# Three-head transformer layer of a graph network: heads centred in the weights, normalisation redistributed over VectorE, ScalarE and GpSimd

## What was changed

- The value weights and the skip weights of all three heads are multiplied by a centring matrix, where before only those of the first head were. Each head also gets two more value columns (`DX = D + 2`), which carry means of the gamma-scaled terms. The scalings of the first two norms add a bias made from them (`shift`), which keeps the next head's sum centred, so the separate means and centrings of the second and third norm are gone; only the last norm keeps its own.
- GpSimd loses its multiplications by gamma and its additions. VectorE takes them (`times_gamma`, `add_next`), on whole groups.
- The scaling by the reciprocal root of the first three norms goes from VectorE, one instruction over the group, to ScalarE, one instruction for each of 20 tiles, in three portions (`scale`).
- `weigh` runs two pairs ahead in three buffers, not one ahead in two. The one-hots move to the end of a step.
- `keep_busy` issues 2 and 1 matmuls in place of 3 and 3.
- The weights' small tiles now lie inside `hot`.

```diff
...
     nc, a, sb, sem, ps = k.nc, k.a, k.sb, k.sem, k.ps
-    HD = H * D
+    DX = D + 2
+    HD = H * DX
     Q = 4
     QUADS, PAIRS = TILES // Q, TILES // 2
     GT = 20
     GP, NG = GT // 2, TILES // GT
     UT = 10
     UP, NU = UT // 2, TILES // UT
-    RQ, VP, XG = 3, 16, 5
-    LB = 14
-    CHAIN = LB + GP + 1
+    RQ, VP, VR, XG = 3, 16, 3, 5
+    LB = 15
+    CHAIN = LB + GP
...
-        vw = sb(ctx, "vw", [K, 2, 2, HD])
+        vw = sb(ctx, "vw", [K, VR, 2, HD])
...
+        right = flat[:, 808:808 + H * DX].rearrange("p (h w) -> p h w", w=DX)
+        centring = flat[:, 1008:1008 + D]
...
-        PIECES = {"mean": {1: 3, 2: 9, 3: 14}, "centre": {1: 4, 2: 10, 3: 16}, "square": {0: -1, 1: 4, 2: 10, 3: 16},
-                  "variance": {0: 0, 1: 6, 2: 11, 3: 17}, "scale": {0: 1, 1: 7, 2: 12, 3: 18}}
+        PIECES = {"square": {0: -1, 1: 3, 2: 7, 3: 13}, "variance": {0: 0, 1: 4, 2: 8, 3: 16}, "gamma": {0: 0, 1: 4, 2: 9},
+                  "polish": {0: 1, 1: 5, 2: 9, 3: 18}, "scale": {0: 1, 1: 5, 2: 9}, "next": {0: 3, 1: 7, 2: 11}, "mean": {3: 12}, "centre": {3: 13}}
 
         def due(what, st):
 
             return [(g, i) for i, at in PIECES[what].items() for g, rest in [divmod(st - CHAIN - at, GP)] if rest == 0 and 0 <= g < NG]
-        centred, squared, summed, normed = ([x_ for st in range(STEPS) for x_ in due(what, st)] for what in ("centre", "square", "variance", "scale"))
-        norms = [x_ for x_ in normed if x_[1] < H]
-        scaled = norms
+        squared, summed, polished, added = ([x_ for st in range(STEPS) for x_ in due(what, st)] for what in ("square", "variance", "polish", "next"))
+        ready = [x_ for x_ in polished if x_[1] < H]
...
-                def scale_and_add(g, i):
-                    c, t = cen[:, g % 2, :, :], sq[:, g % 2, :, :]
-                    n = norms.index((g, i)) + 1
-                    pool.wait_ge(s_norm, n)
-                    pool.tensor_tensor(c, c, wide(gamma[:, i, :].unsqueeze(1), [S, GT, D]), ALU.mult).then_inc(s_gam, 1)
-                    pool.wait_ge(s_gam, scaled.index((g, i)) + 1)
-                    if i < H - 1:
-                        pool.tensor_tensor(t, c, o[:, g % 2, :, (i + 1) * D:(i + 2) * D], ALU.add).then_inc(s_next, 1)
-                        if i == H - 2:
-                            pool.wait_ge(s_next, scaled.index((g, i)) + 1)
-                            pool.sem_inc(s_oused, 1)
-                    else:
-                        pool.tensor_tensor(c, c, wide(beta[:, :].unsqueeze(1), [S, GT, D]), ALU.add).then_inc(s_next, 1)
                 for q in range(RQ):
                     gather(q)
                 for st in range(STEPS):
                     if st % 2 == 0 and st // 2 + RQ < QUADS:
                         gather(st // 2 + RQ)
-                    for g, i in due("scale", st):
-                        if i < H:
-                            scale_and_add(g, i)
...
+                pe.matmul(pD[0:D, 0:2], centring[:, :], gcol[:, :], start=True, stop=True).then_inc(s_fold, 1)
+                pe.wait_ge(s_c, 2)
+                pe.matmul(pD[0:D, 2:4], centring[:, :], both[:, :], start=True, stop=True).then_inc(s_fold, 1)
                 for i in range(H):
                     pe.matmul(pY[0][0:F3, 0, i * W:(i + 1) * W], wk[:, i, :], wq[:, i, :], start=True, stop=True)
-                    if i:
-                        pe.transpose(pY[1][0:F3, 0, i * D:(i + 1) * D], nat[:, i, 0:F3], k.ident[0:D, 0:D])
-                        ins = pe.transpose(pO[0:W, i * D:(i + 1) * D], nat[:, i, F3:F3 + W], k.ident[0:D, 0:D])
-                    else:
-                        pe.wait_ge(s_c, 1)
-                        pe.matmul(pY[1][0:F3, 0, 0:D], nat[:, 0, 0:F3], centring[:, :], start=True, stop=True)
-                        pe.matmul(pO[0:W, 0:D], nat[:, 0, F3:F3 + W], centring[:, :], start=True, stop=True)
+                pe.wait_ge(s_c, 3)
+                for i in range(H):
+                    pe.matmul(pY[1][0:F3, 0, i * DX:(i + 1) * DX], nat[:, i, 0:F3], right[:, i, :], start=True, stop=True)
+                    ins = pe.matmul(pO[0:W, i * DX:(i + 1) * DX], nat[:, i, F3:F3 + W], right[:, i, :], start=True, stop=True)
                 ins.then_inc(s_fold, 1)
                 pe.wait_ge(s_one, 2)
-                pe.wait_ge(s_c, 4)
+                pe.wait_ge(s_c, 6)
...
-                    keep_busy(pe, pY[p % 2][:, 0, :], busy, 3)
+                    keep_busy(pe, pY[p % 2][:, 0, :], busy, 2)
...
-                    keep_busy(pe, pO[:, :], busy, 3)
+                    keep_busy(pe, pO[:, :], busy, 1)
...
+                def scale(g, i, first, last):
+
+                    b = g % 2
+                    act.wait_ge(s_ready, ready.index((g, i)) + 1)
+                    for u in range(first, last):
+                        one = cen[:, b, u, :]
+                        if i < H - 1:
+                            ins = act.activation(one, one, ACT.Identity, bias=shift[:, b, u:u + 1], scale=rstd[:, b, u:u + 1])
+                        else:
+                            ins = act.activation(one, one, ACT.Copy, scale=rstd[:, b, u:u + 1])
+                    if last == GT:
+                        ins.then_inc(s_norm, 1)
...
+                    for c, i in due("scale", st - 1):
+                        scale(c, i, 7, 14)
                     if n == 0 and 1 <= g <= NG:
                         exps(g - 1)
...
+                    for c, i in due("scale", st):
+                        scale(c, i, 0, 7)
+                    for c, i in due("scale", st - 1):
+                        scale(c, i, 14, GT)
+                    for c, i in due("polish", st):
+                        if i == H:
+                            store(c)
...
+                for i in range(2):
+                    dve.tensor_tensor(both[:, i:i + 1], gcol[:, 0:1], pD[0:D, 1:2], ALU.mult)
+                    dve.tensor_scalar(right[:, i, D:D + 1], pD[0:D, i:i + 1], 1.0 / D, None, ALU.mult)
+                ins = dve.tensor_tensor(nat[:, 1:H, F3 + D], nat[:, 1:H, F3 + D], bcol[:, :], ALU.add)
+                ins.then_inc(s_c, 1)
...
-                    if p >= 2:
-                        dve.wait_ge(s_O, p - 1)
+                    if p >= VR:
+                        dve.wait_ge(s_O, p - VR + 1)
                     for i in range(2):
-                        ins = dve.tensor_tensor(vw[:, p % 2, i, :].rearrange("e (i d) -> e i d", i=H), value[:, p % VP, i, :].rearrange("e (i d) -> e i d", i=H),
-                                                wide(alpha[:, g % 2, :, t + i].unsqueeze(2), [K, H, D]), ALU.mult)
+                        ins = dve.tensor_tensor(vw[:, p % VR, i, :].rearrange("e (i d) -> e i d", i=H), value[:, p % VP, i, :].rearrange("e (i d) -> e i d", i=H),
+                                                wide(alpha[:, g % 2, :, t + i].unsqueeze(2), [K, H, DX]), ALU.mult)
                     ins.then_inc(s_vw, 1)
...
-                def means(g, i):
-                    b = g % 2
-                    cur = sq[:, b, :, :]
-                    dve.wait_ge(s_next, scaled.index((g, i - 1)) + 1)
-                    if i == H:
-                        link(dve.scalar_tensor_tensor(cur, cen[:, b, :, :], 0.0, xg[:, g % XG, :, 0:D], ALU.max, ALU.add))
-                        dve.sem_inc(s_res, 1)
-                    link(dve.tensor_reduce(mean[:, b, :], cur, AX.X, ALU.add))
-                    link(dve.tensor_scalar(mean[:, b, :], mean[:, b, :], 1.0 / D, None, ALU.mult))
-
-                def centre(g, i):
-                    b = g % 2
-                    dve.tensor_tensor(cen[:, b, :, :], sq[:, b, :, :], wide(mean[:, b, :].unsqueeze(2), [S, GT, D]), ALU.subtract).then_inc(s_cen, 1)
...
+                def times_gamma(g, i):
+                    b = g % 2
+                    if i == 0 and g >= 2:
+                        dve.wait_ge(s_out, 16 * (g - 1))
+                    cur = cen[:, b, :, :] if i else o[:, b, :, 0:D]
+                    dve.tensor_tensor(cen[:, b, :, :], cur, wide(gamma[:, i, :].unsqueeze(1), [S, GT, D]), ALU.mult).then_inc(s_gam, 1)
+
+                def polish(g, i):
+
                     b = g % 2
                     v_, r, t = ssq[:, b, :], rstd[:, b, :], tmp[:, b, :]
                     dve.wait_ge(s_rstd, summed.index((g, i)) + 1)
                     link(dve.tensor_tensor(t, r, r, ALU.mult))
                     link(dve.tensor_tensor(t, t, v_, ALU.mult))
                     link(dve.tensor_scalar(t, t, -0.5, 1.5, ALU.mult, ALU.add))
+                    if i == H - 1:
+                        dve.tensor_tensor(r, r, t, ALU.mult).then_inc(s_ready, 1)
+                        return
                     link(dve.tensor_tensor(r, r, t, ALU.mult))
-                    if i == 0 and g >= 2:
-                        dve.wait_ge(s_out, 16 * (g - 1))
-                    cur = cen[:, b, :, :] if i else o[:, b, :, 0:D]
-                    done = s_norm if i < H else s_y
```

(129 more changed lines are left out.)

3 lines of the change are left out of this document (2 added, 1 removed).

## The program it belongs to

```python
def _transformer_conv(x, src, dst, edge_attr, Wq, bq, Wk, bk, Wv, bv, We, Wskip, bskip):
    q = x @ Wq.T + bq ; k = x @ Wk.T + bk ; v = x @ Wv.T + bv
    e = edge_attr @ We.T
    ke = k[src] + e
    logits = jnp.sum(q[dst] * ke, axis=-1) / jnp.sqrt(jnp.float32(d))
    m = jax.ops.segment_max(logits, dst, num_segments=n)
    ex = jnp.exp(logits - m[dst])
    den = jax.ops.segment_sum(ex, dst, num_segments=n)
    msg = (v[src] + e) * (ex / den[dst])[:, None]
    return jax.ops.segment_sum(msg, dst, num_segments=n) + x @ Wskip.T + bskip

def _layer_norm(h, g, b):
    mu = jnp.mean(h, axis=-1, keepdims=True)
    var = jnp.mean(jnp.square(h - mu), axis=-1, keepdims=True)
    return (h - mu) * jax.lax.rsqrt(var + EPS) * g + b

s = 0
for i in range(3):
    s = _layer_norm(s + _transformer_conv(X, ..., i), gamma[i], beta[i])
x = _layernorm(x + relu(s))
```

## The kernel as it stood

| | us |
|---|---|
| median of 3 executions | 5166.49 |
| lowest, highest | 5119.02, 5178.64 |
| the profiled execution, its own time | 5141.17 |
| span of its records | 5136.0 |

### Its profile

How to read it: one execution, slowest core, us unless ns; L and a number is a source line. 1 busy time by engine, 2 the same in 40 slices (tenths; PEclk the granted TensorE clock), 3 DMA queues, 4 the chain that set the end, 5 groups by cost and what they waited for, 6 DMA issues and landing times. The chain is left out here.

```text
span 5136.0 us, 76413 instructions
## 1 busy us (share of the span) xinstructions
PE 4126.2 (80%) x21755; PEld 3257.5 (63%) x21755; DVE 3674.1 (72%) x10208; ACT 1499.5 (29%) x3557; POOL 3119.0 (61%) x2805
## 2 busy tenths in 40 slices
PE   7937999989999799999477777497777877778772
PEld 4526889878888667777466776365555555555551
DVE  7864444467777647777577778368888888888887
ACT  0001111111111147777233333233333322333221
POOL 0016777766666557777577777356666665666643
PEclk9965555555555579999655555698888988888885
DMA  4032333433333335444333333221111111111100
GB/s 106 0 112 67 89 86 87 88 73 80 78 80 77 68 82 115 113 113 114 75 92 97 93 98 80 55 45 41 31 42 41 38 42 29 43 40 38 42 13 17
DMA packets 776406, 349.12 MB, mean 68 GB/s; under 512 B 664079, under 2 KB 723179, under 8 KB 773639
## 3 DMA queue, kind: packets, MB, share of 16 engines
q1 hardware_dynamic: 441027, 197.74, 15.7%
q0 software_dynamic: 82112, 84.18, 7.4%
q10 hardware_dynamic: 253000, 64.01, 5.7%
HBM read 255.81 MB, written 89.86 MB: 67 GB/s over the span
## 5 line engine op out<-in xcount | busy, mean ns | idle before, releaser
L1111 POOL DMA_INDIRECT rows<-scaled,w_src x1000 | 955.2, 955 | 407.7 <-issue 300.4
L1697 POOL DMA_INDIRECT rows<-x,w_src x500 | 565.2, 1130 | 191.2 <-issue 151.4
L2050 POOL DMA_INDIRECT rows<-x,w_src x500 | 556.7, 1113 | 143.1 <-issue 142.5
L1435 POOL DMA_INDIRECT rows<-x,w_src x500 | 475.7, 951 | 209.1 <-issue 123.2
L2057 POOL TENSOR_TENSOR cen<-cen,gamma 100x1280 f32<-100x1280 f32 x75 | 217.2, 2895 | 556.5 <-DVE cen L2377 556.5
L1257 PE MATMUL pA<-hot,rows 128*64 128x100 f32 x2000 | 378.1, 374 | 89.7 <-DVE hot L1306 62.3
L1346 PE MATMUL pO<-busy 128*128 128x512 bf16 x750 | 249.2, 448 | 240.5 <-DVE vw L2341 203.0
L1289 ACT ACTIVATE aT<-pA 64x500 f32<-64x500 f32 x200 | 116.2, 581 | 1013.4 <-PE pA L1257 1010.3
L1257 PEld LDWEIGHTS pA<-hot,rows 128*64 128x64 f32 x2000 | 320.7, 222 | 118.3 <-issue 109.6
L1270 PE MATMUL pC<-wa,aT 64*100 64x64 f32 x2000 | 376.2, 370 | 0.0
L2117 PE MATMUL pY<-wyv,rowsT 67*128 67x387 f32 x1000 | 373.6, 495 | 0.0
(11 more groups left out here) (299 smaller groups left out, 9174.3 us busy)
## 6 DMA issues: line engine op xcount, KB each, us to landing
hotT<-rel_rows SPq DMA_DIRECT2D x100, 500.0 KB
stackT<-in_edge_T_dram SPq DMA_DIRECT2D x500, 56.0 KB
rows<-x,w_src POOLq DMA_INDIRECT x1500, 3.2
rows<-scaled,w_src POOLq DMA_INDIRECT x1000
xin<-in_x_dram ACTq DMA_DIRECT2D x100, 125.0 KB
hidden<-y SPq DMA_DIRECT2D x100, 125.0 KB
scaled<-y SPq DMA_DIRECT2D x100, 125.0 KB
xin<-hidden ACTq DMA_DIRECT2D x100, 125.0 KB
```

The source lines that it names most:

```text
L1111: pool.indirect_dma_start(self.rows[:, h, u, 0:D], None, self.table, bass.IndirectOffsetOnAxis(ap=self.k.w_src[:, t:t + 1].bitcast(U32), a ...
L1435: pool.indirect_dma_start(rows[:, b % RB, u, :], None, x, bass.IndirectOffsetOnAxis(ap=k.w_src[:, t:t + 1].bitcast(U32), axis=0)).then_inc ...
L1697: pool.indirect_dma_start(rows[:, b % RB, u, :], None, x, bass.IndirectOffsetOnAxis(ap=k.w_src[:, t:t + 1].bitcast(U32), axis=0)).then_inc ...
L2050: pool.indirect_dma_start(rows[:, q % RQ, u, 0:D], None, x, bass.IndirectOffsetOnAxis(ap=k.w_src[:, t:t + 1].bitcast(U32), axis=0)).then_i ...
```

## A guess before measuring

VectorE and its coupling with GpSimd were taken to bound the three-head layer. 310 us from 22 groups, 15 from early groups and about 25 from the tail gave 5166 − 350 = 4816 us; predicted 4815, between 4710 and 4950.

## Measured

The kernel now needs 3.8% less time.

| | us |
|---|---|
| before, median of 4 executions | 5155.45 (5119.02 to 5178.64) |
| after, median of 4 executions | 4959.16 (4937.92 to 4960.03) |
| ratio after to before | 0.9619, 95% interval 0.9576 to 0.9663 |
| profiled execution after, its span | 4957.6 |

The kernel became 3.8% faster, 196 us. The forecast was 4815 us, between 4710 and 4950: the direction was right, the gain was too large, and the time lies 9 us above the range.

A forecast was written before the change was run, and what follows sets the result against it.

The forecast's parts named there:

- stretching: VectorE in the three-head layer: the polish's first step loses 5 us a group; weighing, one-hots and variance step perhaps 5 more.
- The forecast of 62 to 51 us: Three-head layer: VectorE's busy time falls from about 62 to 51 us a group.
- the small change of own work: VectorE's own work, after operations that leave and come in, falls by some 1.5 us a group.
- The step that failed: Full groups: ScalarE's 15 us on top of 25 stays under VectorE's 51; about 56 us a group, 14 less.
- the delay of the value copies: Three-head layer: some of ScalarE's 60 added scalings a group delay copies on which VectorE waits; no size given.
- the 22 full groups: Three-head layer: about 56 us a group, 14 less, over 22 groups, gives 310 us.
- The fillers: TensorE loses three of six filler matmuls a pair, about 0.8 us; early groups give 15 us.
- the strongest way to a slower kernel: Clock drops for half the stage, real matmuls double there, group near 75 us: about 5290 us; slower given 0.03.
- The lead of two pairs: Three-head layer: with weighing two pairs ahead, TensorE stops waiting for the weighing; no separate size.
- The tail behind the last dot products: End of the layer, without GpSimd passes: gives about 25 us.

## Review

### Why the forecast had the direction right and the gain too large

**The main cause of the gain: VectorE, which bounded the layer, has 12 us less to do a group.** A group is ten pairs of tiles, and 22 of the 25 are full. VectorE was busy 58.9 us of a group's 71.2 us before, and 46.7 us of 62.8 us after. The terms: ending GpSimd's tensor passes took off 10.5 us of stretching, measured with those passes alone given to VectorE; the folded means and centrings took off 6.3 us (two reductions of 1.48, two small steps of 0.18 and two subtractions of 1.49); the three scalings that left took off 4.5 us; the six passes that came cost 9.0, and the shifts about 0.5. That sums to 11.8, against 12.2 measured. The stretching is measured by a run; the other terms are counts times durations. The forecast of 62 to 51 us, 11 less, was right in its step, both in the small change of own work (1.3 us less by this sum, 1.5 forecast) and in the stretching (10 forecast), though both of its levels were 3 to 4 us too high.

**The stretching was rightly read.** In the kernel before, the first step of the root's polish (the correction that follows ScalarE's reciprocal root), 100 x 20, took 1.47 us on average and its neighbours 0.18. The average hides two kinds: of 90 such steps 44 took 2.83 us on average, and each of these ended within 0.1 us of the end of a GpSimd tensor pass. One instance shows how:

```profile
4604.64 4.03 POOL L2060 TENSOR_TENSOR sq<-cen,o 100x1280 f32<-100x1280 f32 x1
...
4605.85 2.86 DVE L2369 TENSOR_TENSOR tmp<-rstd 100x20 f32<-100x20 f32 x1
...
4608.74 0.18 DVE L2370 TENSOR_TENSOR tmp<-tmp,ssq 100x20 f32<-100x20 f32 x1
```

VectorE's small product begins while GpSimd's addition runs, and ends at 4608.71, 0.04 us after GpSimd (4608.67). With the passes on VectorE the same step took 0.177 us. The Trainium skill, page "SBUF — State Buffer", section "SBUF: two separate sides", says that VectorE and GpSimd share a pair of ports under an exclusive lock, which a VectorE operation with two inputs in SBUF must also have when GpSimd reads SBUF. By that rule the step waits for GpSimd's whole pass; the trace agrees, within 0.04 us.

**The step that failed: that VectorE would be idle only 5 us a group, since ScalarE's new work lies under VectorE's.** The forecast went from 51 us of work to a group of 56 us, 14 less than the 70 it saw before. Measured were 62.8 us, 8.4 less: 12.2 us less work (11 forecast), and 3.8 us more idle time, 16.1 us where it had been 12.3 (3 less forecast, from 8 to 5). The forecast had added up ScalarE's time, 25 + 15 us, found it below VectorE's, and named the delay of the value copies without putting a price on it. VectorE's waits for these copies were already 10.8 us a group in the kernel before, and became 12.2; a wait for the store of an earlier group, which the kernel before did not show, added 2.0. The sum itself was near: ScalarE was busy 21.7 us a group before and 39.5 after, 17.8 more. Over the whole layer the forecast added 310 us from the 22 full groups, 15 from the early ones and 25 from the tail. The profiled executions gave 181, a loss of 24, and 19. So the full groups, where this step failed, account for 129 of the 174 us that were missing, and the early groups for 39.

The timeline after the change, 4325 to 4345 us, shows how the scalings reach VectorE:

```profile
4325.03 0.42 PE L2142 MATMUL pX<-ident,logits 128*60 128x128 f32 x1 [2.98 <-DVE logits L2339]
...
4331.91 0.50 ACT L2193 ACTIVATE value<-pY 128x396 f32<-128x396 f32 x1 [1.06 <-PE pY L2107]
...
4332.44 0.56 DVE L2336 TENSOR_TENSOR prod<-pY,xd 128x390 f32<-128x390 f32 x1 [4.61 <-ACT value L2193]
...
4334.10 1.48 PE L2107 MATMUL pY<-wyv,rowsT 67*128 67x393 f32 x4
...
4335.16 2.42 ACT L2239 ACTIVATE cen<-cen,shift,rstd 100x64 f32<-100x64 f32 x7
...
4337.48 0.48 ACT L2193 ACTIVATE value<-pY 128x396 f32<-128x396 f32 x1
4337.86 0.49 ACT L2199 ACTIVATE xT<-pX 65x400 f32<-65x400 f32 x1
4338.00 0.56 DVE L2336 TENSOR_TENSOR prod<-pY,xd 128x390 f32<-128x390 f32 x1 [0.17 <-ACT value L2193]
...
4338.50 0.24 PE L2150 MATMUL pX<-ident,al 60*128 60x60 f32 x1 [1.74 <-ACT xT L2199]
...
4341.26 2.83 PE L2107 MATMUL pY<-wyv,rowsT 67*128 67x393 f32 x4
...
4344.65 0.56 DVE L2336 TENSOR_TENSOR prod<-pY,xd 128x390 f32<-128x390 f32 x1 [2.43 <-ACT value L2193]
```

The first wait, 4.61 us, is not ScalarE's doing: ScalarE itself stood idle 1.06 us for the value products. TensorE had waited 2.98 us for VectorE's logits and then worked at the lower level of its clock (granted clock 0.50 from 4325 to 4330 us). The scalings tell on the pairs behind it. The values of the next pair are ready at 4335.58, but ScalarE has begun seven scalings and copies them only at 4337.48. VectorE has other work meanwhile and waits only 0.17 us. But the copy of the turned node rows stands behind that one, and TensorE stands idle 1.74 us for it. The next value products take 2.83 us where they took 1.48, at a granted clock of 0.50 where it was 1.00, and VectorE waits 2.43 us. So ScalarE, which is 63% busy, held up the others, mostly by way of TensorE. That the clock fell for that idle time is argued from the order of these lines; no run separates the two. From 3700 to 4700 us about 55 of the 194.6 us of waits for the copy came from a copy that began late, and about 140 from value products that ended late.

Two runs measure what the scalings cost on ScalarE. With 17 of the 20 scalings of each norm left out, and their tiles left unscaled, the kernel took 4766.8 us and a group 56.5 us. With all scalings kept, but given to VectorE as five passes over the whole group, it took 4838.5 us, 2.2% less than the change by the ratios (0.9409 against 0.9619), although VectorE then had 8 us more to do a group. Its idle time was 4.2 us, near the 5 forecast, and its waits for the value copies fell from 194.6 to 35.6 us. So moving the scalings to ScalarE, as the change has it, cost more than it saved. Whether their place in ScalarE's program does it, or their mere amount, is not shown: no run moves them within that program.

**The fillers: a second step that failed.** The forecast took fewer filler matmuls as a gain of 15 us in the early groups. These became 24 us longer: the first ten pairs took 48.7 us where they had taken 31.3, with a granted clock of 0.50 and not 0.92. With the fillers put back they took 31.6 us, and with fewer fillers alone, in the kernel before, 48.3. The forecast also took a fall of TensorE's clock as the strongest way to a slower kernel, 5290 us. In the full groups the clock fell, from 0.88 to 0.80 of full speed between 4100 and 4300 us, but at a smaller price: with the fillers put back it was 0.93 and the kernel took 4898.4 us, 61 us less by the medians and 31 by the ratios (0.9558 against 0.9619, the intervals just touching). With fewer fillers alone, in the kernel before, the clock fell to 0.76 and the kernel was 0.7% faster, 5096.6 us. The sign of this edit depends on the rest. A reason would be that before, TensorE was late after each long VectorE block and three fillers stood ahead of the real work, while after, those blocks are short and the clock is worth more; that is argued from the traces, not shown by a run.

**The lead of two pairs** was counted among the gains of TensorE without a number. With a lead of one pair and two buffers the kernel took 4993.1 us, 34 us more by the medians and 0.9% by the ratios, with overlapping intervals: what it is worth, if anything, is not settled. The tail behind the last dot products was forecast 25 us shorter and became 19 us shorter.

### What to carry to other kernels

Work moved to an engine with spare time is not free because the busy times add up below the bounding engine's: look at what stands behind it in that engine's program, and at who waits for that. Here a portion of 2.4 us in front of two copies of 0.5 us held up TensorE, and through it VectorE, and the same work as few wide passes on the bounding engine itself was faster. Before you forecast how far idle time will shrink, read from the trace what it consists of: here most of it was one wait that stood there before the change and stayed. Where a small VectorE instruction takes many times its neighbours' duration, look for a GpSimd tensor pass that ends at the same moment; here all the passes together cost VectorE more by waiting (10.5 us a group) than by doing them itself (9.0).

### What the runs showed of the hardware that was not expected

- Seven scalings of 100 x 64 with a bias and a scale by partition took 2.42 us; their starts lie 0.33 us apart, while the mean duration of one is 0.431 us: neighbouring instructions overlap in the records. Without the bias seven took 1.77 us, with starts 0.24 us apart. The Trainium skill, page "ScalarE: Activation LUTs", section "Rules for kernel authors", budgets about 0.3 us for an instruction whose bias is a pointer, and 0.83 ns an element, which makes, as an estimate, 0.35 us for 64. The trace comes near it, with 0.33 us from start to start.
- Handing 9 us a group of work from GpSimd to VectorE, the bounding engine, made the kernel 1.1% faster.
- The same three fillers fewer made one version of the kernel 0.7% faster and the other 0.6% slower by the ratios, while TensorE's granted clock fell in both (0.88 to 0.76, and 0.93 to 0.80).
- In the first ten pairs, where no normalisation runs yet, the fillers decided the clock level: all three kernels with six fillers a pair took 29.3 to 31.6 us for them, all five with three took 48.3 to 48.7. TensorE's granted clock from 3300 to 3350 us was 0.92 in the kernel before and 0.50 in the one after.
